# Router and folded norm shift of the experts: weights as the stationary side in four column quarters, turned by transposition

### What is the reference?

```python
for l in range(4):                       # x: tokens x 128, after a layer norm of the stream
    logits = x @ rw[l] + rb[l]           # router: 128 x 4
    vals, idx = top_k(softmax(logits), 2); vals = vals / vals.sum()
    xhat = (x - x.mean()) * rsqrt(var(x) + 1e-5)
    xe = xhat[None] * g[l] + b[l]        # gain and shift, one of each for every expert
    h = gelu(xe @ w1[l] + b1[l])         # 128 -> 512
    y = h @ w2[l] + b2[l]                # 512 -> 128
    x = sum over the two chosen experts of vals * (x + y)
```

### What was edited?

The router's weights, padded with zeros to 32 columns, become the stationary side; the four sequences of a group go to the four quarters of 32 columns, so that the logits come out with experts on partitions. ScalarE copies them out and one transposition turns them back. The router now stands before the down product of expert 1, its transposition behind it. The fold puts the shift columns (32 wide) in the quarters with 512 columns of w1 moving; it is copied out and turned by four transpositions. For the first layer it stands before the first transposes; for the others its product stands behind the down of expert 2 and its transpositions behind that of expert 3, in group 1. ScalarE has the two new copies, and VectorE reads the turned values.

```diff
                 for b in range(GB):
-                    ins = pe.matmul(RB[:, b * E:(b + 1) * E], XF[:, par, b * P:(b + 1) * P], D.rw[:, l, :],
+                    ins = pe.matmul(RB[32 * b:32 * (b + 1), 0:P], D.rw[:, l, :], XF[:, par, b * P:(b + 1) * P],
                                     start=True, stop=True)
-                ins.then_inc(s.r_done, 1)
+                ins.then_inc(s.r_made, 1)
+
+            def turn_logits(l, g):
+
+                n = NG * l + g
+                pe.wait_ge(s.lt_ready, n + 1)
+                pe.transpose(RB[:, P:2 * P], LT[:, :], K.ident).then_inc(s.r_done, 1)
...
                 for e in range(E):
-                    for c in range(FC):
-                        ins = pe.matmul(fold_bank(l)[:, e * FC + c:e * FC + c + 1], W1[l % 2][:, e, c * P:(c + 1) * P],
-                                        D.shift[:, E * l + e:E * l + e + 1], start=True, stop=True)
+                    ins = pe.matmul(fold_bank(l)[32 * e:32 * (e + 1), :], D.shift[:, E * l + e:E * l + e + 32],
+                                    W1[l % 2][:, e, :], start=True, stop=True)
+                ins.then_inc(s.fold_made, 1)
+
+            def turn_fold(l):
+
+                pe.wait_ge(s.ft_ready, l + 1)
+                for c in range(FC):
+                    ins = pe.transpose(fold_bank(l)[:, c * P:(c + 1) * P], FT[:, c * P:(c + 1) * P], K.ident)
                 ins.then_inc(s.fold_done, 1)
...
+            fold(0)
             pe.wait_ge(s.fold_read, 1)
             transposes(0, 0, 0)
+            turn_fold(0)
             router(0, 0, 0)
-            fold(0)
+            turn_logits(0, 0)
             up(0, 0, 0, 0)
...
+                    if e == 1 and nxt:
+                        next_folded = l + 1 < NL and not (isinstance(g, int) and g < 2)
+                        pe.wait_ge(s.fold_read, 2 + l + next_folded)
+                        router(*nxt, 1 - par)
                     down(l, g, e)
                     if e == 0 and nxt:
                         transposes(*nxt, 1 - par)
                     if e == 1 and nxt:
-                        next_folded = l + 1 < NL and not (isinstance(g, int) and g < 2)
-                        pe.wait_ge(s.fold_read, 2 + l + next_folded)
-                        router(*nxt, 1 - par)
-                    if e == E - 1 and l + 1 < NL and isinstance(g, int) and g == 1:
+                        turn_logits(*nxt)
+                    if e == E - 2 and l + 1 < NL and isinstance(g, int) and g == 1:
                         pe.wait_ge(s.r_read, NG * l + g + 2)
                         fold(l + 1)
+                    if e == E - 1 and l + 1 < NL and isinstance(g, int) and g == 1:
+                        turn_fold(l + 1)
...
+            def logits_copy(l, g):
+                n = NG * l + g
+                act.wait_ge(s.r_made, n + 1)
+                if some(n):
+                    act.wait_ge(s.r_done, n)
+                act.activation(LT[:, :], RB[:, 0:P], ACT.Copy).then_inc(s.lt_ready, 1)
+
+            def fold_copy(l):
+                act.wait_ge(s.fold_made, l + 1)
+                if l:
+                    act.wait_ge(s.fold_done, l + 1)
+                act.activation(FT[:, :], fold_bank(l), ACT.Copy).then_inc(s.ft_ready, 1)
```

More of the change, by code:

```diff
@@ L1057, in experts @@
         TB = sb("TB", [P, 2, GB, P], F32)
+        LT = sb("LT", [P, P], F32)
+        FT = sb("FT", [P, F], F32)
         G = sb("G", [P, 2, GB, E], F32)
@@ L1175, in fold @@
                 for e in range(E):
-                    for c in range(FC):
-                        ins = pe.matmul(fold_bank(l)[:, e * FC + c:e * FC + c + 1], W1[l % 2][:, e, c * P:(c + 1) * P],
-                                        D.shift[:, E * l + e:E * l + e + 1], start=True, stop=True)
+                    ins = pe.matmul(fold_bank(l)[32 * e:32 * (e + 1), :], D.shift[:, E * l + e:E * l + e + 32],
[5 more added lines that the diff above has]
+                    ins = pe.transpose(fold_bank(l)[:, c * P:(c + 1) * P], FT[:, c * P:(c + 1) * P], K.ident)
                 ins.then_inc(s.fold_done, 1)
-            pe.matmul(TP[:, 0:NL * E], K.ones, D.rw.rearrange("p l e -> p (l e)"), start=True, stop=True)\
+            pe.matmul(TP[:, 0:NL * E].rearrange("p (l e) -> p l e", l=NL), K.ones, D.rw[:, :, 0:E],
+                      start=True, stop=True)\
               .then_inc(s.fold_done, 1)
+            fold(0)
             pe.wait_ge(s.fold_read, 1)
             transposes(0, 0, 0)
+            turn_fold(0)
             router(0, 0, 0)
-            fold(0)
+            turn_logits(0, 0)
             up(0, 0, 0, 0)
@@ L1238, in gelu @@
                        .then_inc(s.gelu_done, 1)
+            fold_copy(0)
             high(0, 0, 0)
+            logits_copy(0, 0)
             tanh(0, 0)
@@ L1252, in body @@
                         high(*nxt, 1 - par)
+                    if e == 1 and nxt:
+                        logits_copy(*nxt)
                     if e == 2 and nxt:
                         tanh(*nxt)
+                    if e == E - 2 and l + 1 < NL and isinstance(g, int) and g == 1:
+                        fold_copy(l + 1)
             layers(act, body)
@@ L1293, in gates @@
                     dve.wait_ge(s.logits, n)
-                dve.tensor_tensor(Ls[:, :, :], RB[:, 0:GB * E].rearrange("p (b e) -> p b e", b=GB),
+                dve.tensor_tensor(Ls[:, :, :], RB[:, P:2 * P].rearrange("p (b c) -> p b c", b=GB)[:, :, 0:E],
                                   sd[:, :].unsqueeze(2).to_broadcast([P, GB, E]), ALU.mult).then_inc(s.r_read, 1)
@@ L1341, in add_fold @@
                 k = slice(E * FC * l, E * FC * (l + 1))
-                dve.tensor_tensor(B1[:, k], fold_bank(l)[:, 0:E * FC], D.b1[:, k], ALU.add).then_inc(s.fold_read, 1)
+                turned = fold_bank(l).rearrange("p (c e m) -> p e c m", c=FC, e=E)[:, :, :, 0]
+                dve.tensor_tensor(B1[:, k].rearrange("p (e c) -> p e c", e=E), turned, D.b1[:, k].rearrange("p (e c) -> p e c", e=E),
+                                  ALU.add).then_inc(s.fold_read, 1)
             dve.wait_ge(s.fold_done, 1)
@@ L1734 @@
             "ys_ready y_turned yt_ready up relu down f_read f_summed f_scaled f_shifted f_added")
-MOE_SEMS = ("w_scaled w_high w_split fold_done fold_read x_transposed xh_ready xl_ready r_done r_read sd_ready "
+MOE_SEMS = ("fold_made ft_ready r_made lt_ready w_scaled w_high w_split fold_done fold_read x_transposed xh_ready xl_ready r_done r_read sd_ready "
             "mus_ready mu_ready logits select sel_logits sel_sum delta_ready th_ready th_read gate_ready "
@@ L1768, in build @@
         w1_first = sb("w1_first", [P, E0, FC0 * P])
-        mrw, mrb = sb("mrw", [P, NL, E0]), sb("mrb", [P, NL * E0])
+        mrw, mrb = sb("mrw", [P, NL, 32]), sb("mrb", [P, NL * E0])
         mcol = sb("mcol", [P, (2 + FC0) * NL * E0])
@@ L1849, in build @@
                 rw=mrw[:, :, :], rb=mrb,
-            gain=mcol[:, 0:NE], shift=mcol[:, NE:2 * NE], b1=mcol[:, 2 * NE:]), CS, A.ctx, sa.c_loaded, K)
+            gain=mcol[:, 0:NE], shift=mcol[:, NE:], b1=mcol[:, 2 * NE:]), CS, A.ctx, sa.c_loaded, K)
         with ExitStack() as tiles:
@@ L1921 @@
         "mw2": I["L0_ffn_w2"].reshape(NL, E0, FC0, P, P).transpose(3, 0, 1, 2, 4),
-        "mrw": I["L0_ffn_router_w"].transpose(1, 0, 2), "mrb": wide(I["L0_ffn_router_b"]), "mcol": mcol,
+        "mrw": np.concatenate([I["L0_ffn_router_w"].transpose(1, 0, 2),
+                               np.zeros((P, NL, 32 - E0), np.float32)], axis=2),
+         "mrb": wide(I["L0_ffn_router_b"]), "mcol": mcol,
         "mb2": wide(I["L0_ffn_b2"]).reshape(P, NL, E0, P),
```

### What does the profiler show before the change?

The page is one execution under the profiler, slowest core; times in us unless marked ns, Lnnn a source line. Parts: engine busy times, 40 slices in busy tenths (PEclk is TensorE's granted clock), DMA queues, the critical chain, the costliest instruction groups (busy, mean ns, idle before and its releaser), DMA issues. The chain is left out here.

```text
span 1765.7 us, 42746 instructions
## 1 busy us (share of the span) xinstructions
PE 1630.7 (92%) x16282; PEld 1345.6 (76%) x16282; DVE 985.4 (56%) x3364; ACT 889.4 (50%) x1358; POOL 676.4 (38%) x847
## 2 busy tenths in 40 slices
PE   6999989999659999999999999999999889995878
PEld 4767756666448988999999999999999756664666
DVE  4667645666766756435345354444454266666675
ACT  4767647676314344443444434444444377773543
POOL 3334343454444442454442644434535333221000
PEclk8999979999769999999999999999999999997999
DMA  5000000000020000010000100000000000000000
GB/s 162 3 3 3 3 13 14 8 8 2 1 84 1 1 1 0 1 55 1 1 0 1 66 1 1 1 1 1 1 1 0 7 14 14 7 1 1 13 13 24
DMA packets 18711, 23.58 MB, mean 13 GB/s; under 512 B 1648, under 2 KB 15472, under 8 KB 17520
## 3 DMA queue, kind: packets, MB, share of 16 engines
q1 hardware_dynamic: 18544, 21.28, 3.7%
HBM read 19.18 MB, written 2.10 MB: 12 GB/s over the span
## 5 line engine op out<-in xcount | busy, mean ns | idle before, releaser
L1237 ACT ACTIVATE moe_HT<-ps,moe_B 128x512 f32<-128x512 f32 x512 | 340.5, 691 | 371.8 <-PE ps L1154 371.0
L1167 PEld LDWEIGHTS ps<-moe_W,moe_HT 128*128 128x128 f32 x4096 | 476.9, 192 | 15.3 <-DVE moe_ACC L1332 5.8
L1167 PE MATMUL ps<-moe_W,moe_HT 128*128 128x128 f32 x4096 | 478.3, 275 | 4.3 <-DVE moe_ACC L1332 4.3
L1332 DVE SCALAR_TENSOR_TENSOR moe_ACC<-ps,moe_G,moe_ACC 128x128 f32<-128x128 f32 x384 | 107.8, 343 | 329.9 <-POOL moe_ACC L1413 200.1
L1152 PE MATMUL ps<-moe_XH,moe_WH 128*128 128x512 f32 x512 | 215.4, 421 | 0.0
L1403 POOL TENSOR_TENSOR moe_ACC<-Y,moe_SG 128x512 f32<-128x512 f32 x32 | 33.3, 1040 | 460.0 <-DVE moe_SG L1320 447.7
L1153 PE MATMUL ps<-moe_XH,moe_WL 128*128 128x512 f32 x512 | 203.2, 397 | 0.0
L1154 PE MATMUL ps<-moe_XL,moe_WH 128*128 128x512 f32 x512 | 202.7, 396 | 0.0
L718 DVE TENSOR_REDUCE negm_a<-ps 128x8 bf16<-128x1024 f32 x128 | 156.2, 1221 | 61.0 <-PE ps L366 56.9
L1413 POOL TENSOR_TENSOR moe_ACC<-moe_ACC,moe_TB 128x512 f32<-128x512 f32 x128 | 163.4, 1276 | 15.2 <-POOL moe_TB L1409 10.2
L627 ACT ACTIVATE PT_a<-ps 128x1024 f32<-128x1024 f32 x128 | 130.9, 1022 | 73.3 <-PE ps L408 70.0
(11 more groups left out here) (287 smaller groups left out, 3064.2 us busy)
## 6 DMA issues: line engine op xcount, KB each, us to landing
moe_W<-mw_d SPq DMA_DIRECT2D x6, 1024.0 KB, 6.0
CS<-ctx_d SPq DMA_DIRECT2D x16, 256.0 KB, 2.9
w_first<-mw_d SPq DMA_DIRECT2D x2, 1024.0 KB, 6.5
out_d<-last_O SPq DMA_DIRECT2D x8, 256.0 KB, 2.2
moe_B<-mb_d SPq DMA_DIRECT2D x4, 256.0 KB, 7.4
rows<-rows_d SPq DMA_DIRECT2D x1, 896.0 KB, 4.8
const<-const_d SPq DMA_DIRECT2D x1, 670.0 KB, 4.0
X<-x_d SPq DMA_DIRECT2D x2, 256.0 KB, 3.5
```

The costliest lines, as they stand in the source:

```text
L1167: ins = pe.matmul(YB[:, e % 2, b * P:(b + 1) * P], HT[:, e % 2, c, b * P:(b + 1) * P], W2[:, l % 2, e, c, :], start=c == 0, stop=c == FC - 1)
L1237: act.activation(HT[:, e % 2, c, :], HB[:, c, :], ACT.Gelu, bias=B1[:, j:j + 1])\
L1332: ins = dve.scalar_tensor_tensor(out=seq(Y, g, b) if e == E - 1 else ACC[:, par, b:b + 1, :], in0=YB[:, e % 2, b * P:(b + 1) * P].unsqueez ...
```

### What were the times without the change?

| | |
|---|---|
| time of the kernel, median of 3 | 1765.32 us (1762.52 to 1765.81) |
| the profiled execution: its time, its span | 1767.6 us, 1765.7 us |
| busy over the span | TensorE 92%, VectorE 56%, ScalarE 50%, GpSimd 38% |
| mixture stage | about 507 to 1398 us of the span |
| granted clock, 537 to 560 us | 1.00 |
| granted clock, 587.8 to 591 and 591 to 595 us (after the fold at 583.8) | 0.50 and 0.68 |
| granted clock, 1028 to 1030.5 and 1030.5 to 1034 us (in and after the fold at 1027.0) | 1.00 and 0.51 |

### Faster or slower?

Change in run time: -0.62%.

The changed kernel takes 1755.9 us (median of 5, 1751.6 to 1757.9) beside 1765.8 us for the one before on the same chip: ratio 0.9938, 95% interval 0.9924 to 0.9952. It is faster by 9.9 us (0.6%), where 28 us had been forecast. The profiled execution has a span of 1756.1 us.

What follows compares the result with a forecast made beforehand. TensorE was taken to bound the mixture stage. Router 14.5, folds 6, clock 5 and start 2.5 us summed to 28 us, taking 1765.3 to 1737 us, between 1724 and 1749.

Steps and rivals of the forecast that it cites:

- the step that took TensorE for the bound of the whole mixture stage: Mixture stage: TensorE, busy 100 of 100 us at full clock, bounds it, so shortening its program there shortens the kernel.
- the start: Start of the mixture stage: first fold fills earlier idle time; gates, gelu's bias and accumulators come 2 us earlier; 2.5 us counted.
- the fold of layer 1 with its clock: Folds of layers 1 to 3: 1.9 of 3.8 us saved each, 6 us in all, plus 5 us for the clock.
- The router's saving: Router of each of 32 groups: 0.98 us replaced by quarter passes and one transposition, saving 0.45 us a group, 14.5 us.
- 0.05 us allowance for changing between quarters and the full array: Router block: 0.05 us allowed for changing modes, beside 0.33 us for eight passes and 0.15 us for one transposition.
- The later folds: Folds of layers 2 and 3: 1.9 of 3.8 us saved each, and no clock fall, counted within 5 us for three folds.
- The feared fall of the clock behind each router: Mixture stage: each quarter-wide router drops the clock, 32 drops of 1.4 to 2.9 us, ending near 1805 us; slower: 0.03.

### Why was the prediction wrong?

The forecast was 28 us less (1737 us, range 1724 to 1749); the kernel became 9.9 us faster, 1765.8 to 1755.9 us. Inside the mixture stage, the only part that the change touches, 12.4 us were gained: 894.4 to 882.0 us from the first matmul to the last down pass. The stage has four layers of eight groups (512 tokens each); "at group 7" means at the start of that group's transposes, counted from the stage's first matmul.

**The main cause is the step that took TensorE for the bound of the whole mixture stage, so that whatever shortens its program shortens the kernel.** The row behind that step was a window of 100 us in the third layer. In the first layer VectorE has a further norm for each of groups 2 to 7, which stands ahead of a combining that TensorE's next down product waits for, and TensorE was already waiting there before the change (4.3 us in three waits). With the start (2.5 us), seven routers (3.2 us) and the fold of layer 1 with its clock (about 3.6 us), the forecast put 9.3 us there; at the last group of that layer the changed kernel was 0.3 us later than the old one. TensorE's waits between 500 and 800 us rose from 12.5 to 20.8 us. With that further norm taken off VectorE in both kernels, the change gained 6.9 us up to that group instead of losing 0.3, the stage became 18.0 us shorter instead of 12.4, and the kernels took 1761.0 and 1742.5 us, 18.4 us apart instead of 9.9. So about a third of what the change can give in the stage, and 7.2 of the 9.6 us that the first layer fell short, is lost to VectorE's norms in the first of four layers.

**A start earlier on TensorE is no start earlier.** The forecast counted 2.5 us for moving the first layer's fold into idle time ahead of the first transposes. The first up product did begin earlier, 12.9 us behind the stage's first matmul and not 16.8, and group 1's transposes came 1.7 us earlier. But between them TensorE now waited 4.0 us for group 1's norm, not 1.6, and the clock was at 0.50 for the 3 us behind that. That norm is slow in both kernels while GpSimd prepares group 0's accumulators: in the changed one eight of its small VectorE operations take 0.90 to 1.27 us each, not 0.16, and each ends 0.02 us behind an operation of GpSimd. That the one holds up the other is argued from these times and was not tested. At group 2 the gain was down to 0.5 us, and the time saved by the fold of layer 1 became a wait of 4.65 us before a down product, with half clock behind it again. With the further norm off VectorE the gain at group 2 was no more than 0.6 us either, while the fold of layer 1 now gave its share: at group 3 it was 5.9 us. With matmuls that nobody reads put in the first and ahead of the second of these idle times, the clock stayed at 2.4 GHz and group 3 came 3.0 us earlier, but the stage gained only 1.4 us in the end. The Trainium skill, "TensorE: Matmul & The Clock Gate", section "The HAM clock gate (the 'warmup' mystery)", says that the clock follows how busy the engine has lately been and falls to 1.2 GHz after idling; these idle times and their filling agree. The falls at the old folds had no idle time before them, so idling does not account for those.

**The router's saving was put at 0.45 us a group and is 0.22 to 0.24.** Both sides were mis-sized. The old block was put at 0.98 us, by dividing busy time by the number of blocks; one of the 32, the first, took 1.87 us at half clock and the others 0.95 on average, and what such a block added between its neighbours (the seam) is 0.90 us, as matmuls overlap at its ends. The new one was put at 0.33 us of passes, 0.15 of transposition and 0.05 of changing over; it has 0.22, 0.10 and 0.33 us. With the eight quarter passes issued twice, the seam grew by only 0.22 us, so 0.33 us of the block's 0.55 are paid once for each block, most of it at three places: the first quarter pass starts 0.32 us behind the last up matmul, not the usual 0.23, and down's first pass 0.20 us and its second another 0.21 us behind, not 0.11. That 0.05 us allowance for changing between quarters and the full array is the term of the router with the largest error. For the 25 routers behind the first layer the forecast had 11.3 us, and they gave 25 x 0.23 = 5.7. The Trainium skill, "TensorEngine Tiling (Array Packing)", section "Tiling Modes", says that changing the tiling mode drains TensorE, while tiles of one mode run in parallel. By that rule the price hangs on the block and not on its passes, and the doubled passes agree.

**The later folds came out as forecast.** 1.9 us of passes and 1.7 us of clock were put down for each; the groups with the folds of layers 2 and 3 went from 31.8 to 28.1 us, of which 0.2 us is the router's, so the fold gave 3.5 us, and the clock in and behind it is at 1.00, where it was at about 0.50 behind the old one. Both parts can be told apart, since behind one old fold, in the kernel with the further norm left out, the clock did not fall: its group took 30.2 us, so a fall costs 1.6 us, and the passes gave the other 1.9 us. With the fold alone changed, these groups gained 3.5 us each (31.8 to 28.3 us) and the stage 7.5 us in all.

**The feared fall of the clock behind each router did not come**: from 597.3 to 1392.6 us the changed kernel's clock is at 2.4 GHz without a break.

The sum: -0.3 us in the first layer (forecast 9.3), 7.0 for two folds (forecast 7.2) and 5.7 for the other routers (forecast 11.3) make 12.4 us in the stage. The kernel's medians show 9.9; the rest lies in unchanged code, which drifts by more than that between executions: in the two profiled ones the changed kernel's stage began 1.3 us later and what follows it took 1.5 us longer. Why it drifts stays open.

### What carries over to other kernels?

A window in which an engine is busy all the time speaks for its own stage only: take one in each layer or phase in which another engine has different work, and look at the waits of the engine that is to be relieved before its saving is counted there. Packing small matmuls into quarters has a price for each visit, here 0.33 us, so the blocks to pack are the long ones (the fold, 3.90 to 1.66 us), and a short one should be taken with as few changes of mode as can be. Price a block by the seam between its neighbours with and without it, not by busy time divided by count.

### What did the runs show of the hardware?

- Matmuls with one moving column keep TensorE busy by the profile (3.60 of 3.60 us) and yet the clock fell to 0.50 in or behind most of them, for 3.4 to 6.8 us, with no idle time before it: in the old kernel at each of its three later folds (3.60 us is the window of 809.0 to 812.6 us, inside one of them), and over the three profiled kernels with this fold at eight of nine. At the ninth it stayed at 1.00. Behind the same sums in quarters with 512 moving columns it stayed at 1.00 for layers 2 and 3 in all five profiled kernels that have them.
- Four float32 quarter passes of 128 columns start within 0.02 us of one another and the next four 0.11 us later, the pace of a single full pass of 128 columns; the four quarters work side by side.
- A float32 transposition of 128x128, wedged between a down and an up product, costs 0.10 us.
- A small operation of VectorE that takes 0.16 us alone took up to 1.27 us while GpSimd worked on 128x512 tiles, and ended 0.02 us behind GpSimd's operation, eight times of eight; other small operations of VectorE in that stretch took their usual 0.15 to 0.17 us.
